# Splitting the score bound into f16 halves before its transpose instead of after it

**Profiler page.** The page is one execution under the profiler, slowest core; times in us unless marked ns, Lnnn a source line. Parts: engine busy times, 40 slices in busy tenths (PEclk is TensorE's granted clock), DMA queues, the critical chain, the costliest instruction groups (busy, mean ns, idle before and its releaser), DMA issues. The chain is left out here.

```text
span 3454.5 us, 72680 instructions
## 1 busy us (share of the span) xinstructions
PE 3133.8 (91%) x24624; PEld 1718.8 (50%) x24624; DVE 2924.2 (85%) x7739; ACT 2755.3 (80%) x5825; POOL 2076.9 (60%) x2186
## 2 busy tenths in 40 slices
PE   3999999999999999999999999999999999999965
PEld 2444554555555555555545455555555555555433
DVE  5768888888888988888988888988888988888775
ACT  1668888888888878888888888888888888888775
POOL 0346667555667555667555667655667655566664
PEclk7999999999999999999999999999999999999987
DMA  3214444444344444345445445445445444445434
GB/s 96 57 35 80 87 96 87 92 88 89 76 94 88 93 87 91 73 93 90 92 87 96 74 87 99 90 82 100 80 81 99 87 85 94 88 76 90 87 71 83
DMA packets 877891, 295.17 MB, mean 85 GB/s; under 512 B 819792, under 2 KB 856400, under 8 KB 877520
## 3 DMA queue, kind: packets, MB, share of 16 engines
q1 hardware_dynamic: 877520, 290.52, 44.1%
HBM read 21.43 MB, written 16.78 MB: 11 GB/s over the span
## 5 line engine op out<-in xcount | busy, mean ns | idle before, releaser
L762 POOL TENSOR_TENSOR split_r<-prob_r,split_r 128x512 f16<-128x512 f32 x768 | 910.4, 1193 | 1017.1 <-DVE split_r L1155 1017.1
L935 ACT ACTIVATE prob_r<-bank_ps 128x512 f32<-128x512 f32 x1024 | 580.5, 593 | 190.1 <-PE bank_ps L1320 186.6
L1120 DVE CUSTOM_DVE_ANT_0 unused<-bank_ps,neg_mask 128x512 bf16<-128x512 f32 x1024 | 663.3, 685 | 79.5 <-PE bank_ps L1303 73.8
L1368 PE MATMUL bank_ps<-val_r,trans_r 128*128 128x256 f16 (+1 forms) x9216 | 626.3, 221 | 70.2 <-DMA trans_r<-split_r 68.7
L1368 PEld LDWEIGHTS bank_ps<-val_r,trans_r 128*128 128x128 f16 x9216 | 517.7, 99 | 287.1 <-issue 125.7
L913 ACT ACTIVATE prob_r<-masked_r,low_r 128x512 f32<-128x512 f32 x768 | 552.0, 720 | 89.2 <-DVE low_r L1109 77.8
L1155 DVE CAST split_r<-prob_r 128x512 f16<-128x512 f32 x768 | 571.5, 749 | 28.3 <-DMA trans_r<-split_r 12.3
L1328 PE MATMUL bank_ps<-prob_r,value_ones 128*64 128x512 f32 (+1 forms) x2048 | 565.6, 612 | 0.5 <-ACT prob_r L935 0.5
L1109 DVE CUSTOM_DVE_ANT_0 masked_r<-bank_ps,neg_mask 128x512 f32<-128x512 f32 x768 | 505.2, 677 | 28.6 <-ACT bank_ps L894 18.4
L901 ACT ACTIVATE bank_ps<-spread_r,near 128x512 f32<-128x512 f32 x640 | 424.5, 687 | 12.4 <-DVE low L1120 6.0
L1319 PE MATMUL bank_ps<-stack 98*128 98x512 f16 x1024 | 398.3, 389 | 19.1 <-DVE low L1120 15.4
(11 more groups left out here) (138 smaller groups left out, 5154.3 us busy)
## 6 DMA issues: line engine op xcount, KB each, us to landing
stack<-qk SPq DMA_DIRECT2D x384, 128.0 KB, 2.5
xcur<-in_x_dram SPq DMA_DIRECT2D x32, 512.0 KB, 4.0
out_dram<-z SPq DMA_DIRECT2D x32, 512.0 KB, 2.9
trans_r<-split_r SPq DMA_TRANSPOSE x768, 3.1
stack<-low_rows SPq DMA_DIRECT2D x128, 4.0 KB
z<-in_L_gnn_W_dram SPq DMA_DIRECT2D x4, 256.0 KB, 5.5
qk<-in_adj_dram SPq DMA_DIRECT2D x1, 1024.0 KB, 9.8
xcur<-in_L_gnn_w_qkv_dram SPq DMA_DIRECT2D x3, 256.0 KB, 4.2
```

The source lines that it names most:

```text
L762: nc.gpsimd.tensor_tensor(split_r[:, j, 1, :], prob_r[:, i, :], split_r[:, j, 0, :], ALU.subtract).then_inc(lo_done.sem, 1)
L935: nc.scalar.activation(prob_r[:, entry("prob", "pt", g, *key), :], bank_ps[entry("bank", "u", g, *key)][:], ACT.Exp).then_inc(exp_done.sem, 1)
L1120: nc.vector.tensor_tensor_reduce(out=unused[:, nth % 2, :], in0=bank_ps[entry("bank", "sq", g, t, b, h)][:], in1=neg_mask[:, b, :], scale= ...
L1368: ins = nc.tensor.matmul(bank[:, at:at + width], trans_r[:, i, pp, jb, :], val(g, layer)[:, vp, jb, cols], start=(n == 0), stop=(n == len( ...
```

**Starting point.**

- time, median of 3: 3456.39 us (3453.8 to 3457.04)
- the profiled execution: time, span: 3456.39 us, 3454.5 us
- TensorE matmuls (PE): 3133.8 us busy, 91% of the span
- TensorE weight loads (PEld): 1718.8 us, 50%
- VectorE (DVE): 2924.2 us, 85%
- ScalarE (ACT): 2755.3 us, 80%
- GpSimd (POOL): 2076.9 us, 60%
- data moved: 295.17 MB, mean 85 GB/s

**Computes.**

```python
def _L1_gnn_ref(x, adj, w_qkv, ln1_g, ln1_b, ln2_g, ln2_b, w1, b1, w2, b2):
    F, N, C = x.shape
    H = 8
    D = C // H
    qkv = jnp.einsum('fnc,ck->fnk', x, w_qkv)
    q, k, v = jnp.split(qkv, 3, axis=-1)
    ...
    scores = jnp.einsum('fnhd,fmhd->fhnm', q, k) / jnp.sqrt(jnp.asarray(D, x.dtype))
    scores = jnp.where(mask, scores, jnp.asarray(-1000000000.0, x.dtype))
    attn = jax.nn.softmax(scores, axis=-1)
    t = jnp.einsum('fhnm,fmhd->fnhd', attn, v).reshape(F, N, C)
    x = _layernorm(x + t, ln1_g, ln1_b)
    ...

# --- layer 0 (adj_resnorm) ---
x = _layernorm(x + _L0_gnn_ref(x, adj, L0_gnn_W, L0_gnn_a), axis=-1)
# --- layer 1 (adj_resnorm) ---
x = _layernorm(x + _L1_gnn_ref(x, adj, L1_gnn_w_qkv, ...), axis=-1)
# --- layer 2 (adj_resnorm) ---
x = _layernorm(x + _L2_gnn_ref(x, adj, L2_gnn_W, L2_gnn_a), axis=-1)
# --- layer 3 (adj_resnorm) ---
x = _layernorm(x + _L3_gnn_ref(x, adj, L3_gnn_W1, L3_gnn_W2, L3_gnn_W3), axis=-1)
return x
```

**Change tried.** Before, `mh` is one VectorE operation that scales the 128x16 block `low` (4 blocks of rows by 4 heads) in float32; `mt` transposes it with four float32 transposes into a PSUM bank; ScalarE copies the result to f16 (`mr`), VectorE subtracts that copy from the bank for the low part (`ml`), and `md` moves both. After, `mh` is three VectorE operations, each waiting for the one before it by a semaphore: the scaling, a cast to f16 and a subtraction that leaves the low part, both into a new tile `low_parts` of 8 columns per block. `mt` is four f16 matmuls of `low_parts` with an f16 identity, which give eight rows, high and low together. `mr` copies the eight rows, closes the bank and releases `md`; `ml` is gone. The assumed duration of `mh` goes from 0.22 to 0.7 us, of `mt` from 0.4 to 0.33, of `mr` from 0.49 to 0.5, and that of `ml`, 0.61, falls away. The scheduler therefore computes all orders anew.

```diff
--- before.py
+++ after.py
@@ -86,7 +86,7 @@
               "xt_hi": "act", "job_hi": "act", "spread": "act", "re": "act", "ex": "act",
               "q_hi": "act", "mr": "act", "ue": "act", "oc": "act", "fo": "act", "el": "act", "ap": "act",
               "xt_lo": "dve", "job_lo": "dve", "hid_hi": "dve", "mk": "dve", "hi_v": "dve",
-              "mx": "dve", "mh": "dve", "ml": "dve", "rp": "dve", "dp": "dve", "rc": "dve", "dv": "dve",
+              "mx": "dve", "mh": "dve", "rp": "dve", "dp": "dve", "rc": "dve", "dv": "dve",
               "em": "dve", "es": "dve", "st": "dve", "nm": "dve",
               "lo": "pool", "hid_lo": "pool", "q_lo": "pool", "add": "pool", "gain": "pool", "skip": "pool", "shift": "pool",
               "gain2": "pool", "sum2": "pool", "rs": "pool"}
@@ -196,11 +196,10 @@
                          opens=[("bank", ("sq", g, t, b, h)) for h in both], closes=[("qk", (g,))])
                     for h in both:
                         task(("mx", g, t, b, h), 0.62, [("sq", g, t, b, both[0])], closes=[("bank", ("sq", g, t, b, h))])
-            task(("mh", g, t), 0.22, [("mx", g, t, b, h) for b in range(NB) for h in range(QUAD)])
-            task(("mt", g, t), 0.4, [("mh", g, t)], opens=[("bank", ("mt", g, t))])
-            task(("mr", g, t), 0.49, [("mt", g, t)] + ([("md", g - 1, t)] if g else []))
-            task(("ml", g, t), 0.61, [("mr", g, t)], closes=[("bank", ("mt", g, t))])
-            task(("md", g, t), 1.0, [("ml", g, t), ("stack", g)], lands=2.2)
+            task(("mh", g, t), 0.7, [("mx", g, t, b, h) for b in range(NB) for h in range(QUAD)])
+            task(("mt", g, t), 0.33, [("mh", g, t)], opens=[("bank", ("mt", g, t))])
+            task(("mr", g, t), 0.5, [("mt", g, t)] + ([("md", g - 1, t)] if g else []), closes=[("bank", ("mt", g, t))])
+            task(("md", g, t), 1.0, [("mr", g, t), ("stack", g)], lands=2.2)
 
         def two_heads(j):
             acc = ("bank", ("acc1", g, j))
@@ -400,6 +399,7 @@
 
         ident32 = sb("ident32", [P, P])
         identb = sb("identb", [P, P], bf16)
+        ident16 = sb("ident16", [P, P], f16)
         neg_mask = sb("neg_mask", [P, NB, N], bf16)
         neg_mask_t = sb("neg_mask_t", [P, NB, N], bf16)
         some_col = sb("some_col", [P, NB])
@@ -426,9 +426,10 @@
         near = [sb(f"near{s}", [P, NB, HEADS[2]]) for s in S2]
         stack = sb("stack", [len(STACK) * D1 + 2, QUAD, 2, CT, N], f16)
         value_ones = sb("value_ones", [P, NB, PAIRS, PAIR_COLS])
-        low_rows = sb("low_rows", [QUAD, 2, CT, N], f16)
+        low_rows = sb("low_rows", [2 * QUAD, CT, N], f16)
         unused = sb("unused", [P, 2, N], bf16)
         low = [sb(f"low{s}", [P, CT, NB, QUAD]) for s in S2]
+        low_parts = [sb(f"low_parts{s}", [P, CT, NB, 2 * QUAD], f16) for s in S2]
         pair_inv = [sb(f"pair_inv{s}", [P, PAIRS, NB, 2]) for s in S2]
         rowsum = [sb(f"rowsum{s}", [P, NB, COLUMNS]) for s in S2]
         rinv = [sb(f"rinv{s}", [P, NB, COLUMNS]) for s in S2]
@@ -500,8 +501,7 @@
         masked_done = Signal("masked_done", "mk")
         hi_dve = Signal("hi_dve", "hi_v")
         largest_done = Signal("largest_done", "mx")
-        low_scaled = Signal("low_scaled", "mh")
-        low_split = Signal("low_split", "ml")
+        low_split = Signal("low_split", "mh")
         pair_recip = Signal("pair_recip", "rp")
         pair_divided = Signal("pair_divided", "dp")
         recip_done = Signal("recip_done", "rc")
@@ -524,6 +524,7 @@
         x_loaded = [sem(f"x_loaded{s}") for s in S2]
         stacked = sem("stacked")
         low_moved = [sem(f"low_moved{t}") for t in range(CT)]
+        low_chain = sem("low_chain")
         out_stored = [sem(f"out_stored{s}") for s in S2]
         STACK_DMAS = len(STACK) * (P // D1)
         transposed = [sem(f"transposed{i}") for i in range(POOLS["trans"])]
@@ -591,7 +592,7 @@
             if kind == "sq":
                 return largest_done.at(*key)
             if kind == "mt":
-                return low_split.at(*key)
+                return low_rows_done.at(*key)
             if kind == "u":
                 return exp_done.at(*key)
             if kind == "acc1":
@@ -712,11 +713,11 @@
                     was = prior("stack", g)
                     if was is not None:
                         sp.wait_ge(*turned_done.last((*was, j, kb, e) for j in range(PAIRS) for kb in range(NB) for e in range(2)))
-                    sp.wait_ge(*low_split.at(g, t))
+                    sp.wait_ge(*low_rows_done.at(g, t))
                     for part in range(2):
                         at = len(STACK) * D1 + part
                         eng.dma_start(stack[at:at + 1, :, 0, t, :],
-                                      low_rows[:, part, t, :]).then_inc(low_moved[t], 16)
+                                      low_rows[part * QUAD:(part + 1) * QUAD, t, :]).then_inc(low_moved[t], 16)
                 elif kind == "tr":
                     unit = (g, *key)
                     was = prior("trans", *unit)
@@ -926,7 +927,7 @@
                     if g:
                         act.wait_ge(*low_landed(g - 1, t))
                     act.wait_ge(*low_turned.at(g, t))
-                    nc.scalar.copy(low_rows[:, 0, t, :], bank_ps[entry("bank", "mt", g, t)][0:QUAD, :]).then_inc(low_rows_done.sem, 1)
+                    nc.scalar.copy(low_rows[:, t, :], bank_ps[entry("bank", "mt", g, t)][0:2 * QUAD, :]).then_inc(low_rows_done.sem, 1)
                 elif kind == "ue":
                     was = prior("prob", "pt", g, *key)
                     if was is not None:
@@ -994,6 +995,7 @@
             after(nc.vector.tensor_scalar(stage_flag, stage_adj, 0.0, 1.0, ALU.is_gt, ALU.subtract))
             after(nc.vector.tensor_scalar(neg_mask[:], stage_flag, MASKED, None, ALU.mult))
             after(nc.vector.tensor_copy(identb[:], ident32[:]))
+            after(nc.vector.tensor_copy(ident16[:], ident32[:]))
             after(nc.vector.tensor_reduce(some_col[:], stage_flag, mybir.AxisListType.X, ALU.max))
             after(nc.vector.tensor_scalar(some_col[:], some_col[:], 1.0, None, ALU.add))
             nc.vector.tensor_copy(stage_some, some_col[:].unsqueeze(2).broadcast_to([P, NB, P])).then_inc(setup_dve, 1)
@@ -1047,6 +1049,7 @@
             split_weight(W["g"], stage_g, WSCALE)
             nc.vector.tensor_tensor(ffn_bias[:], ffn_bias[:], bank_ps[3][:, 0:CT], ALU.add).then_inc(setup_dve, 1)
 
+            links = 0
             for kind, g, *key in ORDER["dve"]:
                 s = g % SLOTS
                 if kind == "xt_lo":
@@ -1125,12 +1128,14 @@
                     dve.wait_ge(*largest_done.last((g, t, b, h) for b in range(NB) for h in range(QUAD)))
                     nc.vector.scalar_tensor_tensor(out=low[s][:, t], in0=low[s][:, t], scalar=LOW_SCALE,
                                                    in1=some_col[:].unsqueeze(2).broadcast_to([P, NB, QUAD]),
-                                                   op0=ALU.mult, op1=ALU.mult).then_inc(low_scaled.sem, 1)
-                elif kind == "ml":
-                    t, = key
-                    dve.wait_ge(*low_rows_done.at(g, t))
-                    nc.vector.tensor_tensor(low_rows[:, 1, t, :], bank_ps[entry("bank", "mt", g, t)][0:QUAD, :],
-                                            low_rows[:, 0, t, :], ALU.subtract).then_inc(low_split.sem, 1)
+                                                   op0=ALU.mult, op1=ALU.mult).then_inc(low_chain, 1)
+                    links += 1
+                    eng.wait_ge(low_chain, links)
+                    nc.vector.tensor_copy(low_parts[s][:, t, :, 0:QUAD], low[s][:, t]).then_inc(low_chain, 1)
+                    links += 1
+                    eng.wait_ge(low_chain, links)
+                    nc.vector.tensor_tensor(low_parts[s][:, t, :, QUAD:], low[s][:, t], low_parts[s][:, t, :, 0:QUAD],
+                                            ALU.subtract).then_inc(low_split.sem, 1)
                 elif kind == "rp":
                     j, = key
                     dve.wait_ge(*turned_back.at(g, j))
@@ -1305,10 +1310,11 @@
                     ins.then_inc(square_done.sem, 1)
                 elif kind == "mt":
                     t, = key
-                    pe.wait_ge(*low_scaled.at(g, t))
+                    pe.wait_ge(*low_split.at(g, t))
                     bank = bank_of("mt", g, t)
                     for b in range(NB):
-                        ins = nc.tensor.transpose(bank[0:QUAD, b * P:(b + 1) * P], low[s][:, t, b, :], ident32[:])
+                        ins = nc.tensor.matmul(bank[0:2 * QUAD, b * P:(b + 1) * P], low_parts[s][:, t, b, :], ident16[:],
+                                               start=True, stop=True)
                     ins.then_inc(low_turned.sem, 1)
                 elif kind == "u":
                     j, kb, e = key
```

**Predicted.** The prediction took TensorE to bound the kernel: -22 us for cheaper transposes and +16 us for waits on the two new VectorE operations gave -6 us, so 3450 us, range 3420 to 3488 us.

**Outcome.** The edit cost 0.78% of the run time.

The changed kernel took 3483.28 us (median of 4, 3479.87 to 3486.34) against 3456.72 us for the kernel before: ratio 1.0078, 95% interval 1.0059 to 1.0095. It is 26.6 us slower, where 3450 us had been predicted.

What follows compares the result with a forecast made beforehand.

Steps and rivals of the forecast that it cites:

- What bounds the kernel: Steady stretch: TensorE, busy 942 of 1000 us, bounds it; VectorE work counts where TensorE waits for it.
- 21 us more on VectorE: VectorE: two added operations, 1.0 us per tile or +64 us, less the 43.1 us PSUM subtraction, +21 net.
- The saving: TensorE's transposes: four in f16 take 0.25 us instead of 0.60, 0.35 less per tile, -22 us over 64 tiles.
- the step that failed: Two VectorE operations before the transpose: 0.5 us each; 0.48 per tile allowed, the other 0.5 counted in half the tiles, +16 us.
- The order: Whole kernel: the order is computed anew, which can shift other waits by 15 us either way.
- the case for the other side: Before the transpose: both new operations stall like the present one, TensorE waits about 1 us more in most tiles; 3485 us; slower 0.36.

**Why the prediction was wrong.**

The cause of the slowdown is the pair of dependent operations that the change puts on VectorE ahead of the transpose: with only these two left out (the low part stays zero), everything else and the order kept, the kernel took 3434.9 us instead of 3483.3. The change also gave every engine a new order, so the steps from the kernel before are:

| | us |
|---|---|
| kernel before | 3456.8 |
| its instructions in the new order | 3468.1 (+11.3) |
| then f16 transposes, one copy of eight rows, no subtraction from PSUM | 3434.9 (-33.2) |
| then the cast and the subtraction ahead of the transpose | 3483.3 (+48.4) |

The sizes hold for this sequence of steps. In the order of the kernel before, the same cheaper transposes, copy and missing subtraction changed nothing clear of the noise (3455.8 us), the two operations then cost 115 us (3571.0), and the new order took 88 us off. Either way the two operations are the largest loss.

- **What bounds the kernel.** The prediction took TensorE, and that was right. TensorE is busy 94% of a steady stretch before and after, and VectorE's busy time could fall by 48.5 us while the kernel became slower. (The prediction had expected 21 us more on VectorE. The three operations and the missing subtraction did add 14 us, but the casts of the probabilities fell from 571.5 to 511.7 us.)
- **The saving.** The prediction took off 22 us for cheaper transposes, with four at 0.25 us. Four took 0.39 instead of 0.60 us, so 0.21 us per tile (one run of the chain for four heads) and 13 us in 64 tiles. The whole cheaper half, with the subtraction from PSUM gone and the bank free sooner, gave 33 us in the new order and 1 us in the order of the kernel before (3455.8). Why it gave nothing there is not shown: TensorE's transposes were busy 13.4 us less (26.4 against 39.8), but all its matmuls together only 3.1 us less (3130.7 against 3133.8), and the wait before the transposes stayed (44.7 against 45.5).
- **What the two operations cost: the step that failed.** The prediction gave each half a stall and 0.5 us, which is near what was measured (619 and 463 ns, 35 ns of hand-over), but let only 16 us of it reach TensorE: 0.48 us per tile hidden by the plan, and half of the rest. Measured were 48.4 us. The room was there: with one operation ahead of the transposes TensorE idled 44.7 us before them in the order of the kernel before and 9.6 us in the new one. TensorE's idle time before the transposes went from 9.6 to 49.5 us with the two operations, and its busy time rose by another 14.6 us, while its mean granted clock went from 0.976 to 0.970. A mean of 0.5 us hides the spread: in one tile the three operations took 0.17 us each, in another 0.59, 1.08 and 1.19. In the 30 tiles in which none of them was held TensorE idled 6.6 us in all before the transposes, in the other 34 it idled 42.9 us, 27.3 of these in the 14 tiles in which all three were held. So the slack covered the tiles that hardly needed it, and not the others. In the order of the kernel before, with less slack at this place, the same two operations cost 115 us (3571.0 against 3455.8).
- **Why they stall.** The three operations read and write SBUF, the on-chip memory that GpSimd works in too. In the changed kernel 72 of their 192 executions took over 0.3 us. Every one of the 72 had a GpSimd operation beside it that had started earlier, and ended 0.03 to 0.04 us after it. The Trainium skill, "SBUF — State Buffer", section "Who interferes with whom", says that a VectorE operation with two SBUF inputs (beside a GpSimd operation that reads SBUF), or a cast in a two-port mode, shares ports with GpSimd, and that whichever issues second is fully blocked. The trace agrees: the subtraction that read PSUM before the change lay between 626 and 680 ns in all 64 cases, 60 of them beside a GpSimd operation, while the three SBUF operations spread from 155 to 1253 ns. No run took the stalls away and kept the operations, so the split of the 48.4 us between stalls and bare duration is read from the rows: 97.1 us busy for the three, of which 64 us are above 170 to 176 ns each, and 42.9 of TensorE's 49.5 us before the transposes lie in tiles with a stall.
- **The clock.** It was left out of the prediction. Of the 28.2 us between the profiled executions of the kernel before and the changed one, 17.9 are TensorE's busy time, although its transposes became 14.3 us cheaper (39.8 to 25.5); its mean granted clock went from 0.978 to 0.970. With all of the new work in the order of the kernel before, after TensorE had idled 4.11 us for three stalled operations, a stretch was granted 0.50 of the clock, the level of 1.2 GHz, and matmuls of 512 columns lasted 0.63 us instead of 0.38. In that order the two operations added 74.6 us of idle time before the transposes and 39.3 us of busy time.
- **The order.** It was allowed 15 us either way in the prediction. The new order alone cost 11.3 us. But this is no property of the new work: with one assumed duration of the old kernel moved by 0.02 us and no instruction changed, the time went up by 21.5 us; with the changed kernel's assumed durations set to 0.68 and 0.40 us, its instructions took 3422.3 us, 61 us less than in its own order. So whether this change is faster or slower than the kernel before depends on the order as much as on the work.
- **The range and the case for the other side.** The range of the prediction, 3420 to 3488 us, held the result, and its case for the other side, both operations stalling as often as the present one and TensorE waiting about 1 us more for most tiles, gave 3485 us; the fault was to count it the less likely. Its mechanism was the right one (29 and 19 of 64 were held, 29 before), but that its number lies within 2 us is in part luck: TensorE waited 39.9 us more before the transposes, 0.6 us per tile, and another 14.6 us of busy time, 11 us of order and a saving of 33 us instead of 22 made up for the rest.

**What to carry to other kernels.**

Before operations between buffers in SBUF are put ahead of an engine that bounds the kernel, read their spread, not the median, in the trace: where a 16-column operation takes 0.17 or 1.2 us, each further link of a dependent chain is another chance to be caught (24, 29 and 19 of 64 here), and slack planned with the mean does not cover it. An operation behind the bounding engine that reads PSUM (0.67 us, every time) can be cheaper than two short ones ahead of it: in the new order the old work took 3468.1 us and the new work 3483.3. Where a list scheduler computes a fixed order from assumed durations, measure new work in the old order and old work in the new one, and try a few neighbouring assumptions: here the order alone moved the time of the same instructions by 11 to 149 us (3571.0 against 3422.3).

**What was not expected of the hardware.**

- A chain of three VectorE operations of 16 columns, each waiting for the one before, was held by GpSimd three times running: 1.23, 1.19 and 1.19 us, with hand-overs of 0.03 to 0.04 us, by the end of which GpSimd's next operation had started. With the new work in the order of the kernel before, the middle one was long in 56 of 64 tiles (median 1152 ns): in 54 tiles the operation just ahead of the chain is the cast that releases GpSimd, and in 53 of these the middle one was held.
- The f16 transposes saved less than an estimate by columns suggested: four took 0.39 us against 0.60 in float32, where 0.25 had been estimated from f16 matmuls of 256 columns. The median of one matmul record is 219 ns against 272.
- The subtraction that read PSUM never stalled: 626 to 680 ns in all 64 tiles, 60 of them beside a GpSimd operation, where the SBUF operations were held up to 1.25 us.
